# Batching the last layer norm of a graph-convolution kernel: 8, 8, 7 and 2 tiles at a time

### What does this kernel compute?

```
X = x                                  # output of the first step
for l in range(4):
    h = einsum('ni,rio->rno', X, W[l])               # 4 relations
    agg = segment_sum(h[etype, src] * inv_deg, dst)  # per node, over its edges
    out = agg + X @ root[l] + bias[l]
    out = layernorm(out) * gamma[l] + beta[l]
    X = elu(out) + X
return layernorm(x + X)                # (x - mean) / sqrt(var + 1e-5), no gamma, no beta
```

### What was edited?

`last` now ends after the statistics. The sum goes into the features' own place (`X`, tile t, which the last layer doesn't need any more), and mean and variance into `mvf`, a row per tile. The wait for the store goes away. After `weigh_rest` of steps 8, 16 and 23, and at the very end, `final_norms` takes the tiles since the last batch (8, 8, 7 and 2): one Newton chain of 15 small instructions on 128 x 8 (7, 2) numbers, then one 128 x 256 instruction for each tile, in place. ScalarE stores a batch with one transfer from `X`, and its loop over tiles is written out.

```
@@ VectorE, last(t)
-                v.tensor_tensor(y, xo, x1[:, t, :], ALU.add).then_inc(s["f_sum"], 1)
+                v.tensor_tensor(features(t), xo, x1[:, t, :], ALU.add).then_inc(s["f_sum"], 1)
                 dve.wait_ge(s["f_sum"], t + 1)
-                if t > 0:
-                    dve.wait_ge(s["out_stored"], t * 16)
-                normalise(t, "f_", y, yo).then_inc(s["f_norm"], 1)
+                v.bn_stats(st6[:], features(t)).then_inc(s["f_stats"], 1)
+                dve.wait_ge(s["f_stats"], t + 1)
+                dve.sem_inc(s["passed"], 1)
+                v.bn_aggr(mvf[:, t, :], st6[:]).then_inc(s["f_mv"], 1)
+
+            def final_norms(b, lo, hi):
+                n = hi - lo
+                half, var = fin_bits[:, 0:n], fin[:, 0, 0:n]
+                est, sq, neg = ([fin[:, 1 + k, 0:n] for k in range(4)], fin[:, 5, 0:n], fin[:, 6, 0:n])
+                root, at = s["f_newton"], b * 15
+                dve.wait_ge(s["f_mv"], hi)
+                v.tensor_scalar(var, mvf[:, lo:hi, 1], EPS, None, ALU.add).then_inc(root, 1)
+                dve.wait_ge(root, at + 1)
+                v.tensor_scalar(half, var.bitcast(I32), 1, None, ALU.logical_shift_right).then_inc(root, 1)
+                dve.wait_ge(root, at + 2)
+                v.tensor_scalar(est[0].bitcast(I32), half, -1.0, float(0x5F3759DF), ALU.mult, ALU.add).then_inc(root, 1)
+                for k in range(3):
+                    dve.wait_ge(root, at + (3 + 4 * k))
+                    v.tensor_tensor(sq, est[k], est[k], ALU.mult).then_inc(root, 1)
+                    v.tensor_scalar(neg, est[k], -0.5, None, ALU.mult).then_inc(root, 1)
+                    dve.wait_ge(root, at + (4 + 4 * k))
+                    v.tensor_tensor(sq, sq, var, ALU.mult).then_inc(root, 1)
+                    dve.wait_ge(root, at + (6 + 4 * k))
+                    v.scalar_tensor_tensor(out=est[k + 1], in0=sq, scalar=3.0, in1=neg, op0=ALU.subtract, op1=ALU.mult).then_inc(root, 1)
+                dve.wait_ge(root, at + 15)
+                for t in range(lo, hi):
+                    m = v.tensor_scalar(features(t), features(t), mvf[:, t, 0:1], est[3][:, t - lo:t - lo + 1], ALU.subtract, ALU.mult)
+                m.then_inc(s["f_norm"], 1)
@@ VectorE, the steps of the last layer      (ends = (8, 16, 23, NT))
                 weigh_rest(t, visits, lm)
+                if t in ends[:-1]:
+                    b = ends.index(t)
+                    final_norms(b, ends[b - 1] if b else 0, t)
             last(NT - 1)
+            final_norms(len(ends) - 1, ends[-2], NT)
@@ ScalarE
-            elu_exp((L - 1) * NT)
-            with act.Fori(1, NT) as t:
-                store_out(t - 1)
+            def store_out(b, lo, hi):
+                act.wait_ge(s["f_norm"], b + 1)
+                act.dma_start(out[lo * P:hi * P, :].rearrange("(t p) d -> p t d", p=P), X[:, lo:hi, :]).then_inc(s["out_stored"], 16)
+            for t in range(NT):
                 elu_exp((L - 1) * NT + t)
-            act.wait_ge(s["f_norm"], NT)
-            act.dma_start(out[(NT - 1) * P:N, :], yo[0:N - (NT - 1) * P, :]).then_inc(s["out_stored"], 16)
-            act.wait_ge(s["out_stored"], 16 * NT)
+                if t in ends[:-1]:
+                    b = ends.index(t)
+                    store_out(b, ends[b - 1] if b else 0, t)
+            b = len(ends) - 1
+            store_out(b, ends[-2], NT - 1)
+            act.dma_start(out[(NT - 1) * P:N, :], X[0:N - (NT - 1) * P, NT - 1, :]).then_inc(s["out_stored"], 16)
+            act.wait_ge(s["out_stored"], 16 * (len(ends) + 1))
```

More of the change, by code:

```diff
@@ L36 @@
 OVER = LEAST * J - 1
+BATCH = 8
 T_LO, T_HI, T_SB = 0, 2, 4
@@ L144, in program @@
         hbx = work[:, 5, 0:NT].bitcast(I32)
+        mvf = sb("mvf", [P, NT, 2])
+        fin = sb("fin", [P, 9, BATCH])
+        fin_bits = sb("fin_bits", [P, BATCH], I32)
         mv = sb("mv", [P, 2])
@@ L186, in tile_bounds @@
             return entry(eng, t + T_LO, 0, NG - 2), entry(eng, t + T_HI, 2, NG), entry(eng, t + T_SB, 0, MAXS)
+        ends = (8, 16, 23, NT)
         def tile_visits(eng, t):
@@ L561, in _ @@
             act.dma_start(x1.rearrange("p t d -> p (t d)"), x1_rows).then_inc(s["x1_back"], 16)
-            def store_out(t):
-                act.wait_ge(s["f_norm"], t + 1)
-                act.dma_start(out[bass.ds(t * P, P), :], yo).then_inc(s["out_stored"], 16)
-            elu_exp((L - 1) * NT)
-            with act.Fori(1, NT) as t:
-                store_out(t - 1)
-                elu_exp((L - 1) * NT + t)
-            act.wait_ge(s["f_norm"], NT)
-            act.dma_start(out[(NT - 1) * P:N, :], yo[0:N - (NT - 1) * P, :]).then_inc(s["out_stored"], 16)
-            act.wait_ge(s["out_stored"], 16 * NT)
+            def store_out(b, lo, hi):
+                act.wait_ge(s["f_norm"], b + 1)
+                act.dma_start(out[lo * P:hi * P, :].rearrange("(t p) d -> p t d", p=P), X[:, lo:hi, :]).then_inc(s["out_stored"], 16)
+            for t in range(NT):
+                elu_exp((L - 1) * NT + t)
+                if t in ends[:-1]:
[5 more added lines that the diff above has]
+            act.wait_ge(s["out_stored"], 16 * (len(ends) + 1))
         @block.vector
```

### What does the profiler show before the change?

How to read it: one execution, slowest core, us unless ns; L and a number is a source line. 1 busy time by engine, 2 the same in 40 slices (tenths; PEclk the granted TensorE clock), 3 DMA queues, 4 the chain that set the end, 5 groups by cost and what they waited for, 6 DMA issues and landing times.

```text
span 2797.9 us, 45858 instructions
## 1 busy us (share of the span) xinstructions
PE 2142.3 (77%) x7689; PEld 1298.2 (46%) x7690; DVE 1675.8 (60%) x6024; ACT 371.0 (13%) x765; POOL 1515.5 (54%) x1591
## 2 busy tenths in 40 slices
PE   1667976777888889898888898887888787765554
PEld 0445444666444455434445563444555434444443
DVE  3988259787445566434456672345567435567776
ACT  0554320232000111100011110000111100000000
POOL 1000033000777777477777756777777477777750
PEclk9878975899778999856889995679899856788776
DMA  4000241000344444333444443344444433333430
GB/s 154 1 0 0 112 155 36 0 0 11 105 120 128 135 144 149 97 105 113 121 134 142 143 127 97 105 120 128 135 143 150 143 105 109 108 111 112 115 87 9
DMA packets 103478, 280.48 MB, mean 100 GB/s; under 512 B 27932, under 2 KB 39306, under 8 KB 103054
## 3 DMA queue, kind: packets, MB, share of 16 engines
q0 software_dynamic: 75264, 205.62, 25.7%
q10 hardware_dynamic: 18198, 62.19, 5.9%
q1 hardware_dynamic: 9848, 10.82, 1.2%
HBM read 219.61 MB, written 58.91 MB: 100 GB/s over the span
## 4 chain that ended last, share of the span: by engine, by line
PE 38%; DVE 18%; issue 14%; DMA 12%; POOL 11%; DVEq 3%; ACT 1%; POOLq 1%; SPq 1%; ACTq 0%
PE acc L458 21%; POOL ring L270 11%; DMA ring<-h_rows,idx 11%; PE hp L367 6%; PE pw L367 6%; DVE S L887 2%; PE acc L449 2%; PE pw L343 1%; DVE hot_s L860 1%; DVE ring L737 1%; DVE hot_n L860 1%; DVE S L910 1%; DVE rs L806 1%; POOLq L181 1%; DVE rsv L803 1%
## 5 line engine op out<-in xcount | busy, mean ns | idle before, releaser
L270 POOL DMA_INDIRECT ring<-h_rows,idx x1568 | 1507.9, 962 | 1193.7 <-issue 904.0
L458 PE MATMUL acc<-ring,S 128*128 x3712 | 1248.7, 472 | 326.6 <-DVE S L910 158.4
L458 PEld LDWEIGHTS acc<-ring,S 128*128 128x128 f32 x3712 | 750.8, 223 | 801.4 <-issue 726.6
L910 DVE TENSOR_SCALAR S<-iota,ecol 128x128 f32<-128x128 f32 x1856 | 605.9, 367 | 792.2 <-PE acc L458 708.4
L367 PE MATMUL hp<-wts,XT 128*128 (+1 forms) x416 | 214.6, 664 | 22.4 <-ACT XT L493 22.4
L367 PE MATMUL pw<-wts,XT 128*128 (+1 forms) x384 | 198.2, 664 | 20.3 <-ACT XT L493 20.3
L551 ACT ACTIVATE work<-work 128x256 f32<-128x256 f32 x100 | 41.7, 417 | 980.7 <-DVE work L940 970.3
L860 DVE TENSOR_TENSOR hot_s<-iota,place 128x400 bf16<-128x400 f32 x196 | 111.8, 571 | 99.9 <-PE acc L410 84.8
L449 PE MATMUL acc<-wts,XT 128*128 (+1 forms) x400 | 121.1, 431 | 41.3 <-issue 36.6
L367 PEld LDWEIGHTS hp<-wts,XT 128*128 128x128 f32 x416 | 84.2, 213 | 122.3 <-issue 122.3
L493 ACT ACTIVATE XT<-tr 128x256 f32<-128x256 f32 x100 | 38.3, 383 | 693.2 <-PE tr L356 683.9
(11 more groups left out here) (204 smaller groups left out, 1407.5 us busy)
## 6 DMA issues: line engine op xcount, KB each, us to landing
h_rows<-hst ACTq DMA_DIRECT2D x100, 512.0 KB, 2.9
ring<-h_rows,idx POOLq DMA_INDIRECT x1568, 2.8
wts<-weights SPq DMA_DIRECT2D x32, 128.0 KB, 3.0
x_rows<-X ACTq DMA_DIRECT2D x1, 3200.0 KB, 10.1
wts<-x_rows ACTq DMA_DIRECT2D x1, 3200.0 KB, 11.6
X<-x SPq DMA_DIRECT2D x1, 3072.0 KB
out<-work ACTq DMA_DIRECT2D x24, 128.0 KB
wts<-roots SPq DMA_DIRECT2D x8, 128.0 KB, 3.0
```

Source lines behind the costliest of these rows:

```text
L270: pool.indirect_dma_start(ring[:, k, :], None, h_gather, bass.IndirectOffsetOnAxis(ap=idx[:, g * J + j:g * J + j + 1], axis=0)).then_inc(l ...
L458: nc.tensor.matmul(accs[t % 2][:, 0:D], S[:, at * J + j, :], ring[:, bass.ds((c + j) % SLOTS, 1), :].rearrange("p a d -> p (a d)"), start= ...
L910: v.tensor_scalar(S[:, at * J + j, :], iota[:, t * P:(t + 1) * P], dst_c[:, bass.ds(c + j, 1)], inv_c[:, bass.ds(c + j, 1)], ALU.is_equal, ...
```

### How long did it take before?

| | |
|---|---|
| median of 3 runs | 2796.46 us (2795.09 to 2799.65) |
| the profiled execution, its time | 2799.68 us |
| the profiled execution, its span | 2797.9 us |
| mean granted TensorE clock, share of full speed | 0.82 |
| busy: PE / DVE / POOL / ACT | 77% / 60% / 54% / 13% of the span |
| gathers of the last layer on GpSimd | 2216.7 to 2709.1 us from the span's start |

### What did the forecast say?

VectorE with its sequencer was taken to bound the last layer from tile 7 on, gathers before. Terms -0.5 - 44.8 + 10.5 + 1.15 = -33.7 us took the profiled 2799.7 to 2766.0; less 3.2 for the median, forecast 2763 us, range 2753 to 2774.

### Faster or slower?

The edit saved 1.5% of the run time.

The kernel after takes 2755.8 us (median of 4 runs, 2754.32 to 2756.11), the kernel before 2795.78 us in the same session (4 runs, 2794.92 to 2799.65). The ratio is 0.985, with a 95% interval of 0.9834 to 0.9866: 40.0 us less. The forecast was 33.7 less.

The account below looks back on a forecast made before the run.

Parts of the forecast that it names:

- tile 6: Last layer, tile 6: it gains only what it lies above the floor set by the gathers, 0.5 us.
- 18 tiles, S after the aggregation: Tiles 7 to 24: the next S follows the aggregation instead of the norm, 2.49 us less each, 44.8 us.
- three batches: After the rests of steps 8, 16 and 23: batches in VectorE's chain add 3.5 us each, 10.5 us.
- the end: Kernel's tail: three more small instructions, a second norm and two transfers for one add 1.15 us.
- What is removed: VectorE's chain per tile: 2.49 us go, bounds 2.3 and 2.7; nothing in tiles 0 to 5.
- What is added: Three batches in VectorE's chain, 3.5 us each, bounds 2.9 and 5.3, and a tail 1.15 us longer.
- Hidden: the store: A batch's 1 MB store occupies ScalarE's queue 3.9 us, within its idle time; delay to gathers taken as nothing.
- VectorE, with its sequencer, is a closed chain: Last layer, late tiles: VectorE and its sequencer alone set the cycle, 15.60 us from one tile's last statistics to the next's.
- Batches in the open: Rival, chance 0.14: the sequencer does not run ahead, each batch costs 5.3 us, giving 2768 us.
- The larger gain: Rival, chance 0.09: S comes 2.7 us earlier per tile and batches cost 2.9 us, giving 2757 us.
- from tile 11 on: Last layer's later tiles: VectorE needs 13.1 us a tile against about 10 to 11 for gathers, so gathers do not bind.
- The signs: Trace checks if right: late tile 13.1 us, TensorE's S waits around 4.4, steps 16 and 23 some 16.6, last exponential near 2753.6.

Follow-up runs that it names:

- The run with the chain kept: Changed kernel with the 12 small Newton instructions kept in every tile, only norms and stores batched; 2795.89 us, ratio to before 1.0002.
- the run with 12 products: Changed kernel with 12 TensorE products nobody reads between first visits and rest, tiles 7 to 24 of the last layer; 2760.93 us, ratio to before 0.9868.

### Why was the prediction right, point by point?

| term | forecast | measured |
|---|---|---|
| tile 6 | -0.5 | -0.8 |
| 18 tiles, S after the aggregation | -44.8 | -44.7 |
| the rests, above all of tiles 7 and 8 | not in it | -2.75 |
| three batches | +10.5 | +7.4 |
| the end | +1.15 | +0.84 |
| sum | -33.7 | -40.0 |

The mechanism held and two sizes were off, both to the same side. With the best bound of every term the prediction's own sum is 39.3 us (33.7 and 3.8 and 1.8), so the measured 40.0 lies just beyond its terms. It lies inside the range of 2753 to 2774 us because the lower end was set some 4 us below what those bounds give, without a reason stated: that part is luck.

**What is removed** came out to 0.1 us, and for the reason given: the norm's place went to the aggregation, and the sequencer's 0.43 us stood behind either. The run with the chain kept confirms the way of counting from the other side: the norm by itself, with the wait ahead of it kept, was worth nothing.

**What is added** is the term that was mis-sized: 3.5 us a batch, with 0.9 of that for "pushing eight norms" and rounding, against 2.5 (7.4 / 3). Pushing cost nothing: the first load starts together with the first norm, and the eight S come out behind the norms without a gap. It also came out below the lower bound of 2.9, since that bound held a batch against the 2.45 us gap alone. In an ordinary tile the S behind the gap wait for TensorE as well (2.54 us for eight); behind a batch TensorE has long done its visits, and they take 2.14. The batch covers the loads and TensorE's slow visits at once. The run with the batch behind the loads shows what the cover is worth: 1.6 to 1.8 us each time.

**Not in the sum** was a gain in the rests of tiles 7 and 8 (3.2 and 4.4 us for 5.0, so 2.4 of the 2.75). Before, TensorE came to such a rest after 4.4 to 6.5 us of idle time; after, tile 7's rest follows 0.66 us of it:

```profile
2494.92 3.01 PE L464 MATMUL acc<-ring,S 128*128 x12 [0.66 <-DVE S L919]
```

Its granted clock in 2495.6 to 2498.8 us is 1.00. That the clock is the cause of these 2.4 us is argued, not shown.

**Hidden: the store.** ScalarE's queue was free after 0.43 us, not 3.9. The store did hold gathers back, for about 2 us each, and tile 9, which the prediction let come 1 us late at most and then not at all, took 17.6 us, and 15.2 with the store moved; that the store is the cause of this is not shown, as said above. The Trainium skill ("DMA: Bandwidth & Descriptors", section "Issuing engines are not separate DMA queues") has transfers that ScalarE, SyncE and GpSimd start run on the same 16 DMA engines and interleave. The trace agrees: 4.8 us to landing beside the store, 2.7 without.

**TensorE waits** were read rightly as waits for VectorE's chain, and the gap of 2.45 us as the sequencer's, against the label in the view. But "VectorE, with its sequencer, is a closed chain" did not quite hold. Already in the cycle of the earlier trace rows the stretch from the last S of the rest to the bias addition (2749.33 to 2754.20) is 4.87 us, TensorE's visits of 3.78 and 1.1 more, where the loads alone need 4.1. For the sum this did no harm: VectorE's loads and TensorE's visits both begin with the S of the rest, and that S came 2.49 us earlier.

**The rivals.** Batches in the open did not happen in after; the run that makes it happen pays 5.3 us at its three batches, as priced (5.4), though its time shows only a part of it. The larger gain (2757) was the nearest, with half its reason: the batches were cheaper, the S was not earlier (2.49 a tile and not 2.7). Gathers do set the pace again in tiles 7 and 8, where the prediction had put its kernel 1 and 3 us above them, and it had the tiles behind wrong: "from tile 11 on" a tile was to need 10 to 11 us of gathers, but tiles 12 to 14 need 11 new chunks each, 13.8 us, more than VectorE's 13.1. They kept their saving only because the kernel had by then fallen behind the gathers (10.8 us in tile 11, 8.8 in tile 15).

**The signs.** A late tile 12.9 us (13.1 forecast); TensorE's waits for S in the late tiles 3.5 to 4.7 us, and 2.1 and 2.2 in tiles 21 and 22 (4.4); the cycles at steps 16 and 23 15.7 and 14.9 us, not 16.6; loads during the norms, yes; the last gather 2704.1 for 2709, by the earlier start alone; the last exponential 2743.6 for 2753.6: 3.9 us by the start, the other 6 by the terms above. Of the signs of an error one showed: relay waits after 2512 us, 0.7 us at most and 2.8 in all, in tiles 8 and 9.

### What carries over to other kernels?

A chain of small dependent instructions is paid for in full on the engine that everybody waits for; a large instruction at its end that nobody waits on can be free, so count from the last wait to the next useful start, and not busy time. Put batched work where the sequencer has loads to do and the partner engine has a backlog: it then covers both, and costs less than its own length. Where a gap stays, two limits may be side by side: take away each alone and both together before believing the label of a wait. And short waits for transfers can mean that the transfers set the pace: count from a tile's last transfer to its result, and see whether that grows from tile to tile.

### What did the runs show of the hardware that was not expected?

- A 1 MB store from ScalarE's queue took GpSimd's gathers beside it from 2.7 us until landing to 4.8 (median of five) at one place and 3.5 (median of seven) at another.
- Three register loads with the loop's end cost VectorE's sequencer about 1.95 us a tile. Beside queued norms they cost nothing; between norm steps that wait for one another they cost about 0.4 us a tile.
- TensorE's sequencer, with four register loads there, needs time of the same size between a rest and the root product: 25.7 us in 16 waits ("issue") in the run with 12 products, where nothing else hid it.

```profile
PE acc L455 <- issue: 25.7, 16, 2.2
```
